# Gathered table rows as two short fp32 halves in 2 KB rows, and items in twos between the mixer's products

**Trace summary.** How to read it: one execution, slowest core, us unless ns; L and a number is a source line. 1 busy time by engine, 2 the same in 40 slices (tenths; PEclk the granted TensorE clock), 3 DMA queues, 4 the chain that set the end, 5 groups by cost and what they waited for, 6 DMA issues and landing times. The chain is left out here.

```text
span 2500.6 us, 37522 instructions
## 1 busy us (share of the span) xinstructions
PE 2016.6 (81%) x11060; PEld 1729.6 (69%) x11060; DVE 1805.3 (72%) x3550; ACT 761.6 (30%) x1591; POOL 1306.1 (52%) x1134
## 2 busy tenths in 40 slices
PE   4556377777756688888888898885599999999997
PEld 2445244444445577777777777785599999999997
DVE  9677566666666566666666666664789999999996
ACT  1334000001001111111111111115066666666664
POOL 0000377677767366666666666620055556655563
PEclk9787698988978799988999998975999999999999
DMA  5233155555557233333333333342278888888884
GB/s 183 86 108 108 57 161 163 154 153 157 153 179 222 85 109 112 109 113 107 111 111 102 107 107 114 101 131 82 101 220 235 235 228 225 236 235 230 225 233 93
DMA packets 261058, 374.06 MB, mean 150 GB/s; under 512 B 37865, under 2 KB 214126, under 8 KB 260943
## 3 DMA queue, kind: packets, MB, share of 16 engines
q1 hardware_dynamic: 192084, 222.96, 28.0%
q0 software_dynamic: 64096, 145.69, 22.6%
q10 hardware_dynamic: 4762, 4.06, 0.5%
HBM read 305.54 MB, written 67.05 MB: 149 GB/s over the span
## 5 line engine op out<-in xcount | busy, mean ns | idle before, releaser
L479 POOL DMA_INDIRECT b_arena<-gt_d,b_idx x880 | 898.6, 1021 | 456.4 <-issue 238.8
L710 DVE TENSOR_TENSOR g_acc<-g_acc,b_bank 128x256 f32 x880 | 368.5, 419 | 409.0 <-PE b_bank L1126 296.8
L1126 PE MATMUL b_bank<-b_arena,b_hot 128*128 128x256 f32 x1760 | 470.7, 411 | 144.3 <-DVE g_acc L710 129.2
L1126 PEld LDWEIGHTS b_bank<-b_arena,b_hot 128*128 128x128 f32 x1760 | 347.9, 203 | 231.7 <-issue 95.0
L1654 PE MATMUL b_bank<-b_part 128*128 128x256 f32 x2688 | 334.4, 284 | 3.7 <-DVE b_part L1750 3.7
L1620 POOL DMA_INDIRECT out<-b_yw,r_slot_row x112 | 205.6, 1835 | 249.4 <-DVE b_yw L1746 232.3
L1654 PEld LDWEIGHTS b_bank<-b_part 128*128 128x128 f32 x2688 | 329.1, 193 | 4.0 <-issue 4.0
L1707 ACT ACTIVATE b_hT<-b_bank,w_vec 128x256 f32<-128x256 f32 x448 | 225.2, 503 | 205.6 <-PE b_bank L1654 204.0
L1668 PE MATMUL b_bank<-b_w_hi,b_part 128*128 128x256 f32 x896 | 257.9, 288 | 0.0
L1668 PE MATMUL b_bank<-b_w_lo,b_part 128*128 128x256 f32 x896 | 253.3, 283 | 0.0
L1668 PE MATMUL b_bank<-b_w_hi,b_h_lo 128*128 128x256 f32 x896 | 253.2, 283 | 0.0
(11 more groups left out here) (299 smaller groups left out, 2947.8 us busy)
## 6 DMA issues: line engine op xcount, KB each, us to landing
w_E<-in_ffn_W SPq DMA_DIRECT2D x112, 1024.0 KB, 6.6
b_arena<-gt_d,b_idx POOLq DMA_INDIRECT x880, 2.8
w_b2e<-in_ffn_b SPq DMA_DIRECT2D x56, 128.0 KB, 3.4
g_acc<-in_x SPq DMA_DIRECT2D x7, 896.0 KB, 16.5
xn_d<-b_groups SPq DMA_DIRECT2D x49, 128.0 KB, 1.8
xT_d<-b_groups SPq DMA_DIRECT2D x49, 128.0 KB, 1.8
gt_d<-g_acc SPq DMA_DIRECT2D x49, 128.0 KB, 1.8
b_groups<-xT_d SPq DMA_DIRECT2D x49, 128.0 KB, 3.4
```

The source lines that it names most:

```text
L479: pool.indirect_dma_start(out=rows[:, i % RING], out_offset=None, in_=gt_d, in_offset=bass.IndirectOffsetOnAxis(ap=idx_s[:, i:i + 1], axis ...
L710: v.tensor_tensor(tile, tile, item_bank(i), ALU.add).then_inc(added, 1)
L1126: pe.matmul(item_bank(i), hot[:, i // UNIT % 2, i % UNIT], rows[:, i % RING], start=True, stop=True).then_inc(summed, 1)
```

**Starting point.**

| What | Value |
|---|---|
| Time, median of 3 runs | 2498.79 us (2497.26 to 2502.26) |
| Time of the profiled execution | 2502.48 us |
| Span of the profiled execution | 2500.6 us |
| Mean granted TensorE clock | 0.893 |
| PE busy | 2016.6 us (81%) |
| DVE busy | 1805.3 us (72%) |
| POOL busy | 1306.1 us (52%) |
| ACT busy | 761.6 us (30%) |
| Moved by DMA | 374.06 MB, mean 150 GB/s |

**Computes.**

```python
xn = _layernorm(x)
# graph part: N_NODES = 6250
agg = segment_sum(xn[src], dst)          # edges after a sort by dst
gnn = ((agg + xn) @ W1 + b1) @ W2 + b2
...
# mixer on xn: 8 heads of 32
x_mid = layernorm(xn) @ Wx.T + bx
q = softmax(x_mid @ Wq.T, axis=-1)       # over the 32 of a head
k = softmax(x_mid @ Wk.T, axis=-2)       # over all nodes
v = x_mid @ Wv.T
h = (q @ (k.T @ v)) @ Wo.T + bo + xn
mix = gelu(layernorm(h) @ W1.T + b1) @ W2.T + b2 + h
x = x + gnn + mix
# then the mixture: 8 experts, the top 2 of each node, hidden 1024
x = x + ffn(_layernorm(x))
```

**Modification.**

- A row of the table is now 2 KB: an upper half, which is the fp32 value rounded to the short fp32 that TensorE takes in one pass (F32R), and a lower half, which is the value minus the upper one, in the same format. For each tile ScalarE writes the upper half from PSUM, TensorE forms identity x tile - identity x upper, and ScalarE copies the lower half. SyncE stores both in one transfer.
- Each item gathers 2 KB rows, and TensorE does two short products that add up in PSUM in place of one fp32 product. `hot` is F32R too.
- k and x_mid go to HBM as one array of 2 KB rows (`kx_d`); q has its own PSUM banks and its own semaphores.
- TensorE takes items in twos between single products of q and kx, between the columns of `up`, within `down`, and around the transposes. VectorE's additions stand one by one between the dependent steps of the softmax and of the layer norm.
- The bias `bo` is folded into the matrix M (as bo / 8 in each of its rows; a softmax row sums to 1 for each of 8 heads), so one addition a pair is gone. Mean and variance come from `bn_aggr`.
- With each pair go 22 items, with each group of the k stage 10.

```diff
-    gt_d = dram("gt_d", (NT * P, C))
+    gt_d = dram("gt_d", (NT * P, 2 * C))
-    k_d = dram("k_d", (NT * P, C))
-    xm_d = dram("xm_d", (NT * P, C))
+    kx_d = dram("kx_d", (NT * P, QK))
...
-            PER_SOFT = (3, 3)
-            PER_K = 9
-            PER_PAIR = (4, 4, 4, 9)
+            PER_SOFT = 6
+            PER_K = 10
+            PER_UP, PER_FRONT, PER_TURN = 8, 8, 6
...
                     pool.indirect_dma_start(
-                        out=rows[:, i % RING], out_offset=None, in_=gt_d,
+                        out=rows[:, i % RING].rearrange("p a c -> p (a c)"), out_offset=None, in_=gt_d,
...
@@ VectorE, soft(n)
+                    ch.tick(v.scalar_tensor_tensor(lg[:, s], q_bank(n), rz[:, n:n + 1], RBb[:, 0:C], ALU.mult, ALU.add))
+                    gather(1)
+                    ch.settle()
...
@@ VectorE, front(n): an item between steps
                     v.wait_ge(h_mm, n + 1)
                     v.wait_ge(pair_in[s], 48 * (n // 2 + 1))
-                    link(v.tensor_tensor(flat(hs), bank[4][:, 0:nt * C], flat(xr[:, s, 0:nt]), ALU.add))
-                    v.sem_inc(h_taken, 1)
-                    link(v.tensor_tensor(hs, hs, bob[:].unsqueeze(1).broadcast_to([P, nt, C]), ALU.add))
+                    v.tensor_tensor(flat(hs), bank[4][:, 0:nt * C], flat(xr[:, s, 0:nt]), ALU.add).then_inc(h_taken, 1)
+                    v.wait_ge(h_taken, n + 1)
                     for t in range(2):
-                        link(v.bn_stats(pst[:, t, :], h[:, s, t % nt, :]))
-                    mean_var(v, link, pst, pm[:], pv[:], pa[:])
-                    gather(between)
+                        paced(v.bn_stats(pst[:, t, :], h[:, s, t % nt, :]))
+                    for t in range(2):
+                        ch.tick(v.bn_aggr(pmv[:, t, :], pst[:, t, :]))
...
@@ ScalarE, table(n)
+                    at_least(a, gt_out[n % STAGED], 16 * (n // STAGED))
+                    a.activation(upper(n % STAGED), bank[5 + n % 2][:, 0:C], ACT.Copy).then_inc(upper_ready, 1)
+                    if n:
+                        rest(n - 1)
+
+                def rest(n):
+                    a.wait_ge(lower_mm, n + 1)
+                    a.activation(lower(n % STAGED), bank[2 + n % 2][:, 0:C], ACT.Copy).then_inc(lower_ready, 1)
...
@@ TensorE, table(n)
+                def rest(n):
+                    pe.wait_ge(g_ready, n + 1)
+                    pe.wait_ge(upper_ready, n + 1)
+                    at_least(pe, lower_ready, n - 1)
+                    pe.matmul(bank[2 + n % 2][:, 0:C], ident[:], tile_of(n), start=True, stop=False)
+                    pe.matmul(bank[2 + n % 2][:, 0:C], minus[:], upper(n % STAGED), start=False, stop=True).then_inc(lower_mm, 1)
...
@@ TensorE, gather(n)
-                        pe.matmul(item_bank(i), hot[:, i // UNIT % 2, i % UNIT], rows[:, i % RING],
-                                  start=True, stop=True).then_inc(summed, 1)
+                        one = hot[:, i // UNIT % 2, i % UNIT]
+                        pe.matmul(item_bank(i), one, upper(i), start=True, stop=False)
+                        pe.matmul(item_bank(i), one, lower(i), start=False, stop=True).then_inc(summed, 1)
...
                 for n in range(NT):
-                    gather(PER_SOFT[0])
+                    gather(2)
                     if n + 2 < NT:
-                        project(n + 2)
-                    gather(PER_SOFT[1])
+                        project_q(n + 2)
+                    gather(2)
+                    if n + 2 < NT:
+                        project_kx(n + 2)
+                    gather(2)
...
@@ TensorE, up(n)
                         mm.then_inc(up_mm, 1)
+                        if j % 2:
+                            gather(2)
...
@@ TensorE, down(n)
+                            if j % 4 == 3:
+                                gather(2)
...
@@ TensorE, the pairs
+                turn_q(1)
                 for n in range(PAIRS + 1):
-                    if n < PAIRS:
-                        turn_q(n + 1)
-                    up(n, range(0, HB // 2))
-                    gather(PER_PAIR[0])
-                    up(n, range(HB // 2, HB))
-                    gather(PER_PAIR[1])
+                    up(n)
                     if n < PAIRS:
                         attend(n + 1)
-                        gather(PER_PAIR[2])
                     down(n)
                     if n < PAIRS:
-                        gather(PER_PAIR[3])
                         turn_z(n + 1)
+                        gather(2)
+                        if n + 2 <= PAIRS:
+                            turn_q(n + 2)
+                        gather(PER_TURN - 2)
```

More of the change, by code:

```diff
@@ L249, in gps_layer @@
             W2 = sb("W2", [P, HB, C])
-            RING, TAKE = 16, 4
-            arena = sb("arena", [P, 2 * WIDTH + 9 * P + 10 * QK])
+            RING, TAKE, STAGED = 16, 4, 4
+            rows = sb("rows", [P, RING, 2, C])
+            upper, lower = ((lambda i, part=part: rows[:, i % RING, part].bitcast(F32R)) for part in range(2))
+            arena = sb("arena", [P, 2 * WIDTH + 9 * P])
             key = [cut(arena, n * WIDTH, WIDTH) for n in range(2)]
             signs = cut(arena, 2 * WIDTH, 9 * P).rearrange("p (n c) -> p n c", c=P)
-            weight_at = 2 * WIDTH + 9 * P
@@ L256, in gps_layer @@
[L256 to L259, removed]
+            ksum = cut(arena, 0, 8 * C).rearrange("p (g c) -> p g c", c=C)
             by_block = lambda a: a.rearrange("p (b c) -> p b c", c=P)
@@ L261, in gps_layer @@
             by_item = lambda a: a.rearrange("p (c b) -> p b c", b=BLOCKS)
[L262 to L267, removed]
-            slots = lambda at, n, width: cut(groups, at * C, n * width).rearrange("p (s c) -> p s c", s=n)
+            groups = sb("groups", [P, 34 * C])
@@ new lines, in gps_layer @@
+            slots = lambda at, n, width: cut(groups, at * C, n * width).rearrange("p (s c) -> p s c", s=n)
+            WxT, Wx, WvBD, WoT = (slots(14 + 2 * n, KC, C) for n in range(4))
+            BD = slots(22, KC, QK)
+            gW1T, gW2 = (slots(26 + 4 * n, GH, C) for n in range(2))
+            assert GH * C == 2 * QK
+            dst_f, src_i, low_f = (cut(groups, 22 * C + n * WIDTH, WIDTH) for n in range(3))
+            spread_t = cut(groups, 22 * C + 3 * WIDTH, NT * BLOCKS)
+            assert 3 * WIDTH + NT * BLOCKS <= 12 * C
@@ L269, in gps_layer @@
             xn, xT, xTq, W12 = slots(0, 4, C), slots(4, 4, C), slots(8, 4, C), slots(12, KC, C)
-            lg, q, xm = slots(14, 2, QK), slots(18, 2, C), slots(20, 2, C)
-            xg, xg2 = (cut(groups, n * 14 * C, 14 * C).rearrange("p (b t c) -> p b t c", b=2, t=7) for n in range(2))
+            lg, q, kx = slots(14, 2, C), slots(16, 2, C), slots(18, 2, QK)
+            kxg = cut(groups, 0, 28 * C).rearrange("p (b t a c) -> p b t a c", b=2, t=7, a=2)
+            xg, xg2 = kxg[:, :, :, 0, :], kxg[:, :, :, 1, :]
@@ L309, in gps_layer @@
             pst = sb("pst", [P, 2, 6])
-            pm, pv, pr, pa, pb = (sb(f"pair{n}", [P, 2]) for n in range(5))
+            pmv = sb("pmv", [P, 2, 2])
+            pr, pa, pb = (sb(f"pair{n}", [P, 2]) for n in range(3))
             bank = [ps(f"bank{n}", [P, 512]) for n in range(8)]
@@ L337, in gps_layer @@
             g_ready = sem("g_ready")
-            gt_out = sem("gt_out")
+            upper_ready = sem("upper_ready")
+            lower_mm = sem("lower_mm")
+            lower_ready = sem("lower_ready")
+            gt_out = [sem(f"gt_out{n}") for n in range(STAGED)]
             sorted_ = sem("sorted")
@@ L357, in gps_layer @@
             xTq_in = [sem(f"xTq_in{n}") for n in range(4)]
-            xm_ready = sem("xm_ready")
-            xm_out = [sem(f"xm_out{n}") for n in range(2)]
-            qkx_mm = sem("qkx_mm")
+            q_mm = sem("q_mm")
+            kx_mm = sem("kx_mm")
+            q_taken = sem("q_taken")
+            k_seen = sem("k_seen")
             q_shift = sem("q_shift")
@@ L470, in _ @@
                         in_offset=bass.IndirectOffsetOnAxis(ap=item_chunk[:, b:b + 1], axis=0)).then_inc(items_in, 16)
-                pool.wait_ge(gt_out, 16 * NT)
+                for g in range(STAGED):
+                    pool.wait_ge(gt_out[g], 16 * len(range(g, NT, STAGED)))
                 pool.wait_ge(idx_ready, 1)
@@ L488, in _, with store_table @@
                     sp.dma_start(acc[:, 7 * g:7 * g + 7], w["x"].rearrange("(g t p) c -> g p t c", p=P, t=7)[g]).then_inc(x_in, 16)
+                def store_table(n):
+                    sp.wait_ge(upper_ready, n + 1)
+                    sp.wait_ge(lower_ready, n + 1)
+                    sp.dma_start(rows_of(gt_d, n), rows[:, n % STAGED].rearrange("p a c -> p (a c)")).then_inc(gt_out[n % STAGED], 16)
                 for n in range(NT):
@@ L534, in _ @@
                         sp.wait_ge(k_sum, g - 1)
-                    for to, d in ((xg, k_d), (xg2, xm_d)):
```

(105 more changed lines are left out.)

59 lines of the change are left out of this document (32 added, 27 removed).

**After the run.** The edit saved 5.1% of the run time.

The changed kernel takes 2373.2 us (2371.25 to 2378.5, 4 runs) against 2500.53 us before on the same chip. The ratio is 0.9487, with a 95% interval of 0.9452 to 0.9521: 127 us or 5.1% faster. The forecast was 2404 us, in a range from 2335 to 2480.

The account below looks back on a forecast made before the run. The prediction took TensorE's rate, together with its ping-pong with VectorE, to set the pair stage. From 2499 us it took 95 (pair stage) and 15 (softmax stage) and added 15 (table stage): 2404 us, range 2335 to 2480.

Parts of the forecast that it names:

- No engine is full, and GpSimd's 1.29 us an item is the floor of the pair stage: Pair stage: no engine is full; GpSimd's floor for 506 items is 653 us, which allows a gain of 151 us.
- 0.285 us less of TensorE's work on an item frees the pair stage: Pair stage: two short products cost TensorE 0.25 us an item instead of 0.535; 144 us less work, 95 us counted as gain.
- The dropped bias addition and the spread additions are inside that: Pair stage, VectorE: both edits were counted within the 95 us gain, with no size of their own.
- The softmax stage gains 15 us: Softmax stage, 294 items: 410 us against a floor of 379, but doubled gather bytes raise the DMA share; 15 us gained.
- The table stage loses 15 us: Table stage: ScalarE and TensorE each get about 0.75 us more a tile, and VectorE already waits for them; 15 us lost.
- The mixture is untouched: Mixture, behind the item stages: no change in time was forecast, so it has no term in the sum.
- Busy DMA engines hold up GpSimd: Item gathers: strongest way to slower; 1.7 + 0.27 us an item, about 2780 us in full, 2560 in part; slower: 0.10.

**Why the direction was right and the reason was not.**

The main cause of the gain is neither the short halves nor the order of the products. It is the hand-over between TensorE and VectorE: even numbers of items in every block, and a shorter chain of VectorE between them. The kernel before with only these two edits took 2380.11 us against 2500.09 beside it, 120 us of the change's 127 us. Even counts alone (10 for 9 and 4, 4, 4, 10 for 4, 4, 4, 9 with a pair; 2 and 4 for 3 and 3 with a softmax tile) gave 80 us, the shorter arithmetic alone 43 us. That the forecast of 2404 us lay near the measured 2373 is in the main luck: its largest term, 95 us in the pair stage (the hidden layer, two tiles at a time, from 836 to 1640 us), stood for a cause that gave nothing there, and the 102 us that the stage did fall came from two edits without a term of their own.

- **No engine is full, and GpSimd's 1.29 us an item is the floor of the pair stage: right.** In the pair stage before, TensorE was busy 688 of 804 us and GpSimd 512. The changed stage ended near that floor: GpSimd took 1.36 us an item, 95% of its time in the middle of the stage is its own work and issue, and with upper halves alone one product an item instead of two left the stage at 696.4 us against 696.5.
- **0.285 us less of TensorE's work on an item frees the pair stage: wrong.** This was the term that carried the sum (95 us), from the reading that TensorE's rate sets the stage. With fp32 rows and fp32 products put back in the changed kernel the time was 2370.47 us, with the old order of the pair stage 2383.6 us, and with both 2373.33 us, the same as the change. The size was off too: against the kernel with fp32 rows put back, the halves took 0.13 us an item off TensorE's busy time (555 against 618 us in the middle of the stage), while its granted clock was 0.92 instead of 0.99. TensorE didn't wait because it was slow; it waited for VectorE, and VectorE for it. An item can only be added once its neighbour in the same PSUM bank is summed. With 21 items a pair, in every other pair the block ahead of `down` ended on the first of two. VectorE stood until the next products were through (2.82 us in one such pair at 1300 us), and then TensorE stood for the half of the layer norm that had been put off (4.29 us, against 2.24 in the next pair). With the shorter arithmetic and still 21 items in every pair, the pairs with such a block took 33.6 us and the others 27.7, so it is the odd block and not the number of items. VectorE's wait covers both items because they share a bank. The Trainium skill, "PSUM — Partial Sum Buffer", section "PSUM bank collisions raise a hardware error", asks for semaphores between engines by bank and quadrant of partitions, or more simply by bank. No run here shows a collision.
- **The dropped bias addition and the spread additions are inside that: wrong.** They were given no term of their own. In the old order, with even counts, the bias addition and seven small steps in place of two bn_aggr are worth 48 us (750.3 against 702.1 us of pair stage), about 1.9 us a pair: all of their length. They stand in the first half of the layer norm, so the four items behind them and the second half, for which TensorE's last block waits, come later by it. With even counts TensorE waited 2.2 to 2.4 us there in two pairs with the long arithmetic and 0.47 us in one with the short. Spreading the additions adds little once the counts are even: with the old order put back the pair stage took 708.3 us instead of 701.9.
- **The softmax stage gains 15 us: 23 measured, for another reason.** Even counts alone on the kernel before brought it from 402.9 to 380.6 us, as far as the whole change (379.6) and with the same 6 items a tile, and so to the floor of 379 us that the prediction had named. The doubled bytes cost nothing there, though the DMA share rose from 0.53 to 0.83 (0.86 was forecast).
- **The table stage loses 15 us: wrong in sign.** The first gather came 11 us earlier. With halves it came at 286.8 to 287.4 us in four kernels; with fp32 rows and the same new layout at 295.9, 296.9 and 298.2, and with fp32 rows and the old layout at 292.6 to 298.3 in four. TensorE's granted clock from 125 to 240 or 250 us was 0.79 without and 0.84 with the halves. That the extra products keep the clock up, and that this shortens the sort's transposes, is a reading of these numbers and wasn't tried alone.
- **Not in the sum: the k stage, between the softmax and the pairs, 23 us longer.** The doubled gathers get in the way of the load of k and x_mid; with rows of 1 KB the stage was 146.9 us instead of 164.7. So the halves cost 18 us there, give back about 10 in the table stage and about 4 in the softmax stage (383.4 to 386.1 us in the three kernels with fp32 rows in the new layout), and bring nothing elsewhere that these runs show.
- **The mixture is untouched: nearly.** From the last product of `down` to the end it took 843.2 us instead of 853.6. Before, eight items were left behind `down`, and the next stage's first product came 7.4 us after it; now none is left and it comes after 2.0. The other 5 us are about as much as this part differs among the kernels with even counts (840.3 to 847.8).
- **Busy DMA engines hold up GpSimd: did not happen.** A gather took 1022 ns against 1021, at a DMA share of 0.71 to 0.83. The price given for it, 2780 us, was also too low by its own terms: 1730 us for the items instead of 1355 is 375 us on top of 2499, so about 2874 us. The 2780 still takes off the gains in the softmax and pair stages, which stages bound by GpSimd's issue wouldn't have given.

Open: whether the short products would have gained something on the kernel before with its odd counts and long arithmetic, where TensorE waited for VectorE in all pairs but the first. They were only taken away, never added alone.

**What to carry to other kernels.**

Before giving work to a faster instruction, read what ends the idle time of both partners of a hand-over. When each waits for the other, look for a wait that covers two units (a shared PSUM bank, a pair of buffers) and for a block that ends on the first of them, since the second then lies behind all the work in between. When several edits come together, take each away and then all of them: here three reversals (order, rows, both) moved the time by 11 us at most. Taking the arithmetic back gave the first hint (48 us), and only the two inconspicuous edits on the old kernel showed where 120 of 127 us came from.

**What the runs showed of the hardware.**

- **A stall costs TensorE more than its length.** In one pair of the kernel before, TensorE stood 4.29 us for VectorE; the eight item records behind took 3.78 us instead of 1.89, and the granted clock from 1309.0 to 1312.5 us was 0.50, that is 1.2 instead of 2.4 GHz. From 1282 to 1303 us, where it was busy 20.9 of 21 us, it had been 1.00. In the pair stage the granted clock was 0.91 before, and 0.98 in the kernel with even counts and short arithmetic, whose TensorE did the same fp32 products. The Trainium skill, "TensorE: Matmul & The Clock Gate", section "HAM oscillation — how this bites in real kernels", describes the same thing for a kernel that waits for DMA between bursts: each burst starts at half clock. This trace agrees, with VectorE as the one waited for.
- **GpSimd's time for a gather doesn't depend on the row's length here.** It was 1021 ns with 1 KB and 1022 ns with 2 KB rows, while the median from issue to landing rose from 2.8 to 4.0 us. The Trainium skill, "Perfetto Trace Analysis", section "DMA Instruction — SWDGE (GPSIMD)", says that such an instruction ends in the profile when its last descriptor is written, not when the data has moved. The trace agrees: the instruction kept its length while the landing came later.
- **Less work for TensorE lowered its clock.** With upper halves alone and one product an item instead of two, its clock in the pair stage was 0.87 instead of 0.93, and the stage took the same time (696.4 against 696.5 us).
